# A state-space layer's first three weight tiles and two of its products, moved into the end of the layer before

### What is the reference?

```python
x = layernorm(x + attention(x))                      # layer 0
x = layernorm(x + ffn_of_argmax_blocks(x))           # layer 0
x = layernorm(x + mamba2(x))                         # layer 1, the state-space layer
x = layernorm(x + gated_ffn(x))                      # layer 1
# mamba2: 128 heads of 64, 8 groups, state 128, chunks of 128
proj = hidden @ in_proj_w.T                          # gate, x, B, C, dt
gate, xBC, dt = split(proj)
xBC  = silu(causal_conv4(xBC) + conv_b)
dt   = clip(softplus(dt + dt_bias), 0.001, 100)
dA   = dt * -(1..128);  cs = cumsum(dA) in each chunk
Y    = chunked scan of exp(cs differences), B, C, x*dt  + x*D
out  = groupwise_rmsnorm(Y * silu(gate)) * norm_w @ out_proj_w.T
```

### What does the change do?

The three ring buffers' loads, splits and semaphores move into layer 0. The loads are issued once the last attention's output product has freed the raw buffer; ScalarE makes the high parts at steps 5, 6 and 7 of the last stage, GpSimd the low parts behind them, into the place of the attention's `qT` and `kT` (layer 1 lays its own tiles round that place). TensorE computes `dh0` (12 matmuls) ahead of the last transposition, and `B0` (12 matmuls) behind it, into the banks in which layer 1 expects them; both need only tokens 0 to 511. In layer 1 the prologue raises the two banks' semaphores, computes `dh1`, then `B1` ahead of the transpositions of dt, and leaves out what was done. The first eight credits of the banks are given in another order, and the eight banks and the ring's semaphores are shared by both layers.

```diff
@@ -251,8 +251,13 @@
         vx = sb("vx", [P, TPB, NHKV, 3 * HD])
+        ahead["at"] = nc.sbuf_base
         qT = sb("qT", [P, GROUPS_OF_4, SEQ], F32R)
         kT = sb("kT", [P, 2, NHKV // 4, SEQ], F32R)
+        wh, wl = ahead["wh"], ahead["wl"] = [
+            nc.alloc_sbuf_tensor_at(name, [P, RING, KT * P], F32R, offset=ahead["at"] + n * RING * KT * P * 4)
+            for n, name in enumerate(("wh", "wl"))]
+        wraw = raw[:, 0:RING * KT * P].rearrange("p (r c) -> p r c", c=KT * P)
         sm = sb("sm", [P, 4, 3 * P])
@@ -287,7 +292,7 @@
         loaded = {n: sem(f"{n}_loaded") for n in ("x", "xT", "consts", "wqkv", "wo", "ffn", "dt")}
-        dt_high = sem("dt_high")
+        dt_high, dt_low = sem("dt_high"), sem("dt_low")
         prepared = sem("a_prepared")
@@ -458,6 +463,27 @@
                 transposes((b, "x2T", t), "v" if (b, t) == (BATCH - 1, 0) else "y", [keep["x"][:, b * TPB + t, k * P:(k + 1) * P] for k in range(KT)])
+
+            def first_steps():
+
+                pe.wait_ge(dt_low, 1)
+                pe.wait_ge(*bk.drained((1, "x2T", TPB - 1)))
+                lower = [[keep[x][:, k, 0:TOK // 2] for x in ("xh", "xl")] for k in range(KT)]
+                split_product("dh0", "h1", [(wdh[:, k, :], wdl[:, k, :], *lower[k]) for k in range(KT)])
+
+            def first_weights():
+                lower = [[keep[x][:, k, 0:TOK // 2] for x in ("xh", "xl")] for k in range(KT)]
+                pe.wait_ge(ahead["low"], 1)
+                split_product("B0", "s0", [(wh[:, 0, k * P:(k + 1) * P], wl[:, 0, k * P:(k + 1) * P], *lower[k])
+                                           for k in range(KT)])
+
+            def split_product(name, region, parts):
+
+                out = begin(name, region)
+                for k, (w_h, w_l, x_h, x_l) in enumerate(parts):
+                    nc.tensor.matmul(out, w_h, x_h, start=(k == 0), stop=False)
+                    nc.tensor.matmul(out, w_h, x_l, start=False, stop=False)
+                    nc.tensor.matmul(out, w_l, x_h, start=False, stop=(k == KT - 1))
 
@@ -520,8 +546,12 @@
                     rank(att, 1)
+                if b == BATCH - 1:
+                    first_steps()
                 if ffn is not None:
                     back(b, 1)
+                if b == BATCH - 1:
+                    first_weights()
 
@@ -545,6 +575,9 @@
             sp.dma_start(dt_bias, io["dt_bias"]).then_inc(loaded["dt"], 16)
+            sp.wait_ge(*bk.filled((BATCH - 1, "wo", 1)))
+            for n in range(RING):
+                sp.dma_start(wraw[:, n, :], io["win"][n:n + 1].rearrange("a p c -> p (a c)")).then_inc(ahead["loaded"][n], 16)
 
@@ -598,6 +631,10 @@
                         combine(nxt, *QKV[d - 1])
+                    if b == BATCH - 1 and 5 <= d < 5 + RING:
+                        pool.wait_ge(ahead["high"], d - 4)
+                        nc.gpsimd.tensor_tensor(wl[:, d - 5, :], wraw[:, d - 5, :], wh[:, d - 5, :].bitcast(F32),
+                                                ALU.subtract).then_inc(ahead["low"], 1)
                 if nxt is not None:
@@ -681,6 +718,9 @@
                         nc.scalar.activation(wdh, wdt, ACT.Copy).then_inc(dt_high, 1)
+                    if b == BATCH - 1 and 5 <= d < 5 + RING:
+                        act.wait_ge(ahead["loaded"][d - 5], 16)
+                        nc.scalar.activation(wh[:, d - 5, :], wraw[:, d - 5, :], ACT.Copy).then_inc(ahead["high"], 1)
                     if b == BATCH - 1 and d == 16:
@@ -852,7 +892,7 @@
                     dve.wait_ge(dt_high, 1)
-                    nc.vector.tensor_tensor(wdl, wdt, wdh.bitcast(F32), ALU.subtract)
+                    nc.vector.tensor_tensor(wdl, wdt, wdh.bitcast(F32), ALU.subtract).then_inc(dt_low, 1)
                     keep_low(b, 0)
@@ -908,6 +948,7 @@
 STAGED = 16
+RING = 3
 
@@ -989,11 +1030,11 @@
 
-        RING, TXS, XSS = 3, 3, 2
+        TXS, XSS = 3, 2
+        ahead = ssm["ahead"]
         wraw = raw[:, 0:RING * KT * P].rearrange("p (r c) -> p r c", c=KT * P)
         fraw = raw[:].rearrange("p (r c) -> p r c", r=2)
-        wh = sb("wh", [P, RING, KT * P], F32R)
-        wl = sb("wl", [P, RING, KT * P], F32R)
+        wh, wl = ahead["wh"], ahead["wl"]
         oraw = shared[:].rearrange("p (n c) -> p n c", c=HID)
@@ -1004,18 +1045,20 @@
         yt = sb("yt", [P, 2, HALF])
+        below = sb("below", [P, P])
+        rs = sb("rs", [P, 3, NT])
+        upper = sb("upper_stats", [P, NT // 2, 12])
+        sb("room", [P, (ahead["at"] - nc.sbuf_base) // 4])
+        sb("in_weights", [P, 2 * RING * KT * P])
         yg = sb("yg", [P, UNITS, TOK])
...
         ssq = sb("ssq", [P, TOK])
-        below = sb("below", [P, P])
-        rs = sb("rs", [P, 3, NT])
-        upper = sb("upper_stats", [P, NT // 2, 12])
         par = ssm["par"]
         ncs = ssm["ncs"][:].rearrange("p t h -> p (t h)")
-        ps = [ctx.enter_context(nc.psum_tensor(f"b_ps{k}", [P, BANK], F32)) for k in range(8)]
+        ps = ahead["ps"]
 
@@ -1080,10 +1123,10 @@
         rs_done = mid("rs_done", list(range(RSQRT_STEPS + 1)))
-        w_loaded = [sem(f"w_loaded{r}") for r in range(RING)]
+        w_loaded = ahead["loaded"]
         rows_loaded = [sem(f"rows_loaded{b}") for b in range(BATCH)]
-        w_hi = Signal(sem("w_hi"), SUBS)
-        w_lo = Signal(sem("w_lo"), SUBS, credit=RING)
+        w_hi = Signal(ahead["high"], SUBS)
+        w_lo = Signal(ahead["low"], SUBS, credit=RING)
         o_loaded = Signal(sem("o_loaded"), 1)
@@ -1154,10 +1197,7 @@
 
-            load_in(0, 0)
             sp.dma_start(par[:], io["par"]).then_inc(par_loaded, 16)
-            load_in(0, 1)
-            load_in(0, 2)
             sp.dma_start(ssm["rows"][:, :, SEQ:ROW], io["low"]).then_inc(padded, 16)
@@ -1202,7 +1242,7 @@
 
-            for k in (6, 7, 0, 1, 4, 5, 2, 3):
+            for k in (7, 1, 4, 5, 6, 0, 2, 3):
                 nc.scalar.activation(ssm["credit"][:, k:k + 1], cst("ident")[:, 0:1], ACT.Copy).then_inc(bk.free_t[k].sem, 1)
@@ -1397,8 +1437,6 @@
             bc_, h = conv_halves(-1), conv_halves(0)
-            for n in range(RING):
-                weights_hi(0, n)
             for k in range(2):
@@ -1494,7 +1532,7 @@
             nc.gpsimd.tensor_scalar(below[:], cst("tri"), 1.0, BIG, ALU.subtract, ALU.mult).then_inc(below_done, 1)
-            for n in range(5):
+            for n in range(RING, 5):
                 weights_lo(0, n)
@@ -1999,17 +2037,17 @@
             bc_, h = ([c[0] for c in conv_halves(j)] for j in (-1, 0))
-            for k in range(2):
-                name = f"dh{k}"
-                pe.wait_ge(*bk.freed(ph, name))
-                out = ps[bk.bank(ph, name)][:]
-                for n in range(KT):
-                    x_h, x_l = (keep[x][:, n, k * HALF:(k + 1) * HALF] for x in ("xh", "xl"))
-                    nc.tensor.matmul(out, wdh[:, n, :], x_h, start=(n == 0), stop=False)
-                    nc.tensor.matmul(out, wdh[:, n, :], x_l, start=False, stop=False)
-                    last = nc.tensor.matmul(out, wdl[:, n, :], x_h, start=False, stop=(n == KT - 1))
-                last.then_inc(*bk.full(ph, name))
-            in_half(ph, 0, 0, bc_[0])
+            for name in ("dh0", bc_[0]):
+                pe.sem_inc(bk.full_t[bk.bank(ph, name)].sem)
+            pe.wait_ge(*bk.freed(ph, "dh1"))
+            out = ps[bk.bank(ph, "dh1")][:]
+            for n in range(KT):
+                x_h, x_l = (keep[x][:, n, HALF:TOK] for x in ("xh", "xl"))
+                nc.tensor.matmul(out, wdh[:, n, :], x_h, start=(n == 0), stop=False)
+                nc.tensor.matmul(out, wdh[:, n, :], x_l, start=False, stop=False)
+                last = nc.tensor.matmul(out, wdl[:, n, :], x_h, start=False, stop=(n == KT - 1))
+            last.then_inc(*bk.full(ph, "dh1"))
+            in_half(ph, 0, 0, bc_[1])
             for t in range(NT):
@@ -2018,7 +2056,6 @@
                     last.then_inc(*bk.full(ph, name))
-            in_half(ph, 0, 0, bc_[1])
             in_half(ph, 0, 1, bc_[2])
```

More of the change, by code:

```diff
@@ L226, in dt_weights, with layer0 @@
     return wdt, shared[:, HID:HID + P], wdh, wdl
-def layer0(nc, sem, io, keep, shared, rounded, raw, cst):
+def layer0(nc, sem, io, keep, shared, rounded, raw, ahead, cst):
     with ExitStack() as ctx:
@@ L270, in layer0 @@
         mn = sb("mn", [P, 4, 2])
-        ps = [ctx.enter_context(nc.psum_tensor(f"a_ps{k}", [P, BANK], F32)) for k in range(8)]
+        ps = ahead["ps"]
         ra, rb = (res[:, n, :].rearrange("p (h d) -> p h d", d=HD) for n in range(2))
@@ L2449, in build @@
             rounded = c2.enter_context(nc.sbuf_tensor("q_or_out_rounded", [P, 4 * HID], F32R))
+            ahead = {"loaded": [c2.enter_context(nc.semaphore(f"w_loaded{r}")) for r in range(RING)],
+                     "high": c2.enter_context(nc.semaphore("w_hi")), "low": c2.enter_context(nc.semaphore("w_lo")),
+                     "ps": [c2.enter_context(nc.psum_tensor(f"ab_ps{k}", [P, BANK], F32)) for k in range(8)]}
```

(3 more changed lines are left out.)

### What does the profiler show before the change?

How to read it: one execution, slowest core, us unless ns; L and a number is a source line. 1 busy time by engine, 2 the same in 40 slices (tenths; PEclk the granted TensorE clock), 3 DMA queues, 4 the chain that set the end, 5 groups by cost and what they waited for, 6 DMA issues and landing times. The chain is left out here.

```text
span 2219.8 us, 38190 instructions
## 1 busy us (share of the span) xinstructions
PE 2105.7 (95%) x11176; PEld 1587.2 (72%) x11176; DVE 1578.0 (71%) x3197; ACT 1190.4 (54%) x2856; POOL 826.0 (37%) x698
## 2 busy tenths in 40 slices
PE   6899998998999999999999999999999999989998
PEld 4555555545777777877777787787787777767877
DVE  3566666565888599489589768948958967867345
ACT  3554545412676477377457546737736845653330
POOL 4452533311344145245325424514533542453230
PEclk9799999999999999999999999999999999999999
DMA  6000000002889587787867958769777795722101
GB/s 253 9 3 1 16 1 1 1 0 63 232 215 226 115 231 192 112 228 191 162 169 197 181 121 218 185 108 241 187 134 198 197 177 149 177 70 82 51 10 39
DMA packets 241908, 285.39 MB, mean 129 GB/s; under 512 B 9376, under 2 KB 210336, under 8 KB 241056
## 3 DMA queue, kind: packets, MB, share of 16 engines
q1 hardware_dynamic: 241696, 282.86, 52.2%
HBM read 280.20 MB, written 103.02 MB: 173 GB/s over the span
## 5 line engine op out<-in xcount | busy, mean ns | idle before, releaser
L1869 PE MATMUL b_ps<-xh_keep,wh 128*128 128x512 f32 x1152 | 459.1, 399 | 4.0 <-DVE yt L1615 2.1
L1871 PE MATMUL b_ps<-xh_keep,wl 128*128 128x512 f32 x1152 | 450.0, 391 | 0.0
L1870 PE MATMUL b_ps<-xl_keep,wh 128*128 128x512 f32 x1152 | 449.0, 390 | 0.0
L1454 POOL TENSOR_TENSOR wl<-raw_weights,wh 128x512 fp32r<-128x512 f32 x144 | 187.3, 1301 | 350.4 <-ACT wh L1215 348.7
L1568 DVE SCALAR_TENSOR_TENSOR xs<-b_ps,par,xs 128x510 f32<-128x510 f32 (+2 forms) x384 | 284.8, 742 | 44.6 <-ACT xs L1236 31.2
L1596 DVE TENSOR_TENSOR decayed<-b_ps,b_scores 128x384 f32<-128x384 f32 x512 | 266.8, 549 | 35.5 <-ACT b_ps L1265 20.2
L1264 ACT ACTIVATE b_ps<-rows,ncs 128x256 f32<-128x256 f32 x512 | 238.9, 467 | 85.5 <-DMA rows<-skewed_rows 51.5
L1869 PEld LDWEIGHTS b_ps<-xh_keep,wh 128*128 128x128 f32 x1152 | 217.1, 188 | 50.8 <-issue 3.9
L1871 PEld LDWEIGHTS b_ps<-xh_keep,wl 128*128 128x128 f32 x1152 | 216.5, 188 | 46.7
L1870 PEld LDWEIGHTS b_ps<-xl_keep,wh 128*128 128x128 f32 x1152 | 217.2, 189 | 42.8
L1475 POOL TENSOR_TENSOR ssq<-ssq,sq 128x512 f32<-128x512 f32 x112 | 144.4, 1289 | 211.3 <-ACT sq L1273 211.3
(11 more groups left out here) (259 smaller groups left out, 4095.1 us busy)
## 6 DMA issues: line engine op xcount, KB each, us to landing
rows<-skewed_rows SPq DMA_DIRECT2D x252, 384.0 KB, 4.1
skewed_rows<-sum_rows SPq DMA_DIRECT2D x63, 1024.0 KB, 11.6
raw_weights<-win_dram SPq DMA_DIRECT2D x144, 256.0 KB, 7.2
skewed_rows<-sum_rows SPq DMA_DIRECT2D x63, 512.0 KB, 13.4
qkv_or_out_weights<-wout_dram SPq DMA_DIRECT2D x8, 2048.0 KB, 16.0
w<-w_dram SPq DMA_DIRECT2D x2, 3584.0 KB, 23.1
raw_weights<-wgu_dram SPq DMA_DIRECT2D x11, 512.0 KB, 3.5
draw<-wd_dram SPq DMA_DIRECT2D x1, 2816.0 KB, 10.6
```

The lines of the kernel that those rows point to most:

```text
L1454: nc.gpsimd.tensor_tensor(wl[:, n % RING, :], wraw[:, n % RING, :], wh[:, n % RING, :].bitcast(F32), ALU.subtract).then_inc(w_lo.sem, 1)
L1869: nc.tensor.matmul(out, w_h, x_h, start=(k == 0), stop=False)
L1870: nc.tensor.matmul(out, w_h, x_l, start=False, stop=False)
L1871: last = nc.tensor.matmul(out, w_l, x_h, start=False, stop=(k == KT - 1))
```

### How long did it take before?

| what | us |
|---|---|
| time, median of 3 | 2222.38 |
| the profiled execution's own time | 2221.68 |
| its span | 2219.8 |
| TensorE busy in the span (95%) | 2105.7 |
| VectorE busy (71%) | 1578.0 |
| ScalarE busy (54%) | 1190.4 |
| GpSimd busy (37%) | 826.0 |

### What did the forecast say?

The prediction took TensorE's idle wait and halved clock at the seam to delay VectorE's chain, whose start sets the end. Gain 4.2 - 1.2 = 3.0 us, so 2219.4 us, range 2216.7 to 2222.4.

### Did it help?

The kernel needs nearly the same time, 0.22% less.

| | before | changed |
|---|---|---|
| time, median of 22 runs | 2222.6 us (2218.46 to 2232.33) | 2219.48 us (2212.3 to 2224.18) |
| ratio of the runs | | 0.9978, 95% interval 0.9968 to 0.9988 |
| span of the profiled execution | 2219.8 | 2212.8 |

The ratio is a gain of 4.9 us (2.7 to 7.1), the difference of the medians 3.1 us. The spans differ by 7.0 us, but 2.82 us of that lie ahead of the seam: VectorE starts its last layernorm write of layer 0 at 521.14 us before and at 518.32 us changed. So I count everything from that write (the seam is the stretch from there to the first products of layer 1).

What follows compares the result with a forecast made beforehand.

Steps and rivals of the forecast that it cites:

- The wait is filled and the clock stays full: Layer seam: dt's lower half (2.73 us) goes into TensorE's 4.55 us layernorm wait; only some 1.8 us idle left, clock full.
- 4.2 us for the start of VectorE's chain: Layer 1's start: dt's transpositions begin near 532.1 instead of 536.34, 4.2 us earlier, and VectorE's softplus and convolutions follow.
- 1.2 us given back at the sums of dA: Cumulative sums: TensorE waits about 4 us, its clock falls, VectorE's 2.5 us gap grows; 1.2 us charged.
- VectorE runs almost without a gap from there to the loop, so the rest shifts: From dt's transpositions to the loop: VectorE's start sets the end; the rest of the kernel only shifts.
- Slower by the low clock or GpSimd's splits: Low clock covers first products after the barrier and sums; splits delay last feed-forward's masks: 2224 us; slower by over 0.2%: 0.05.

### Why was the prediction right, and where it was off?

The prediction said 2219.4 us; 2219.48 us was measured, and the gain of 4.9 us by the ratio lies inside its range. That the two times agree to 0.1 us is luck: the gain forecast was 3.0 us, the medians differ by 3.1, the ratio says 4.9 (2.7 to 7.1), and one term of the sum was too small by 0.8 us.

Times in this part are counted in the profiles from the start of VectorE's last layernorm write in layer 0. They end at VectorE's first step on dt (it adds dt's bias) or at its first convolution step in the loop; "the gap" is VectorE's longest wait between the two. The main cause is TensorE's clock and one product at the seam. Before, TensorE sat idle for 4.55 us ahead of layer 0's last transposition, was granted 0.50 of its clock (1.2 GHz) between 525 and 530 us, and took 10.71 us for the 36 matmuls from layer 1's start to the transpositions of dt. Changed, 12 of them (dh0) stand in that wait, the clock stays at 1.00, and the 24 that layer 1 still has there take 5.55 us. That is 5.16 us: 2.73 for the twelve that are gone, 2.43 from the clock.

- **The wait is filled and the clock stays full: right.** The step on dt came after 15.91 us before and after 10.89 changed. With dh0 back in layer 1 and only B0 moved it came after 16.07 us, and the kernel stood at 1.0002 of the old time. With the kernel before and dh0's matmuls as mere filling of that wait, computed again later, it came after 13.65 us. With only the early loads and splits of the weight tiles kept it came after 15.98 us.
- **4.2 us for the start of VectorE's chain: mis-sized; 5.0 us were measured** (15.91 to 10.89). The term that was off is the start behind the barrier: I took the old 1.34 us between the last work of layer 0 and the first product of layer 1, so that layer 1 would start 5.5 us behind the start of the layernorm write. It was 0.60 us, and 4.63. B0's last matmul ended at 4.03 us, as forecast (4.1).
- **1.2 us given back at the sums of dA: right in mechanism and size.** TensorE waits 3.9 us for dA instead of 1.2, the clock falls (0.66 between 540 and 545 us), and the gap grows by 1.26 us, 2.54 to 3.80. With 12 throw-away matmuls in that wait the clock stayed at 1.00 and the gap was 2.54 again. That the size fits is luck: 1.2 was the middle between nothing and 2.5, not a reading.
- **VectorE runs almost without a gap from there to the loop, so the rest shifts: right up to the loop.** Its work up to the gap is 18.60 and 18.58 us; the loop is reached 3.59 us earlier (51.85 to 48.26). From the loop's start to the end the profiles have 1646.8 us before and 1646.2 changed. But over all eight kernels this stretch has 1644.9 to 1653.4 us in single profiles, so the profiles do not show how much of the 3.6 us gets through. The ratio says 4.9 us (2.7 to 7.1) for the whole change, which 3.6 us fits; that the rest only shifts is not shown closer than that.
- **Slower by the low clock or GpSimd's splits: did not come as a whole.** VectorE waited up to 8.5 us for GpSimd in the last feed-forward, but TensorE did not. With only the early loads and splits the kernel took 1.0014 of the old time (1.0000 to 1.0028), so a cost of them that the change pays too is not ruled out.

What the sum did not show is that the second half of the change, B0's product behind the last transposition, gives nothing that can be seen. With dh0 moved and B0 left in layer 1, the step on dt came after 10.98 us, against 10.89, and the whole time stood at the same ratio, 0.9978. The loop was reached after 45.59 us, against 48.26: 1.29 us of that is the smaller gap (2.51 us), 1.49 the chance encounter of VectorE and GpSimd told below. B0 ahead of the barrier holds it up by 1.37 us and in exchange fills TensorE's wait there (0.60 us instead of 2.00), which saves 1.46 us of low clock: the 24 matmuls take 5.55 instead of 7.01 us. And the change lets B1 take B0's place ahead of the transpositions of dt. With those put ahead of B1, the step on dt came after 8.17 us, the loop after 43.02, and the kernel stood at 0.9960 (0.9946 to 0.9974) of the old time. Whether that order needs B0 moved stays open, as no run has it with B0 in layer 1.

### What carries over to other kernels?

A wait of TensorE at a seam can cost twice: its own length, and slow products behind it (2.43 us here). Fill it with products whose operands are ready, even a part of it, and ask next what comes behind: TensorE that arrives early at the next wait for VectorE can pay there (1.26 us here). Order the work behind a seam by who waits for it: what the long chain of another engine needs goes first, products that only keep TensorE busy go behind it, where they fill the next wait.

### What did the runs show of the hardware?

**The clock behind a wait.** After waits of 4.55 us every profile shows the low clock. After two shorter ones, 1.8 and then 2.0 us with four transpositions between, both profiles show it for a part of the products (means of 0.66, and of 0.75 and 0.91); after 1.8 and 0.6 us with B0 between, none of three does. Ahead of the loop's second pair of scores TensorE waits 2.27 to 2.41 us in four profiles and 1.28 to 1.37 us in four: the low clock follows in the first four and in none of the others. The Trainium skill, page "TensorE: Matmul & The Clock Gate", Part 1, says that the monitor's window runs freely, so that the moment of the change differs from run to run. The traces agree that the same instructions do not always meet the same clock. The changed kernel, the one with dh0 alone moved and the one with filling in the wait for dA hold the same instructions in layer 0 up to the last transposition. Between 440 and 465 us TensorE's waits in them are the same, none over 0.82 us, yet the mean clock (third number from the end) is 0.93, 0.86 and 1.00:

```profile
440.00:465.00 25.00, 21.36 (x87) 11.78 (x88) 18.23 (x55) 3.84 (x8) 2.08 (x1) 0.93 0.09 32
440.00:465.00 25.00, 21.36 (x85) 11.96 (x84) 17.55 (x54) 4.33 (x9) 2.08 (x1) 0.86 0.09 32
440.00:465.00 25.00, 21.36 (x91) 10.99 (x91) 18.10 (x55) 3.84 (x8) 2.09 (x1) 1.00 0.10 32
```

Each kernel was profiled once, so what the clock did behind a wait is known for one execution of each; that such short waits always do the same is not shown. In the two profiles with a wait of 2.00 us the products behind it lost nearly the same: 1.55 us (7.01 against twice 2.73 for 24 matmuls) and 1.5 us (9.69 against three times 2.73 for 36).

**VectorE and GpSimd on one another's way.** From the end of VectorE's gap to the loop it took 13.50 to 13.56 us in four profiles and 14.80 to 15.83 in the other four. The difference starts with two steps of VectorE that read two operands from SBUF. The first fence is from the timeline of the changed kernel, the second from that of the one with filling in the wait for dA:

```profile
558.72 1.44 POOL L1542 TENSOR_TENSOR rows<-rows,below 128x256 f32<-128x256 f32 x2 [5.30 <-DMA rows<-sum_rows]
...
559.45 2.94 DVE L1616 SCALAR_TENSOR_TENSOR xs<-tx,xs 128x512 f32<-128x512 f32 x2
...
560.10 1.75 POOL L1492 TENSOR_TENSOR wl<-raw_weights,wh 128x512 fp32r<-128x512 f32 x1
```

```profile
557.71 1.91 POOL L1542 TENSOR_TENSOR rows<-rows,below 128x256 f32<-128x256 f32 x2 [5.41 <-DMA rows<-sum_rows]
...
558.34 0.68 DVE L1616 SCALAR_TENSOR_TENSOR xs<-tx,xs 128x512 f32<-128x512 f32 x1
...
559.18 0.98 DVE L1616 SCALAR_TENSOR_TENSOR xs<-tx,xs 128x512 f32<-128x512 f32 x1 [0.16 <-ACT tx L1292]
...
559.58 1.73 POOL L1492 TENSOR_TENSOR wl<-raw_weights,wh 128x512 fp32r<-128x512 f32 x1
```

The pair takes 2.94 us in the one and ends at 560.16 (1.82 us after its start) in the other. Where it is long, GpSimd's split is under way when the second step would start, and the step ends only behind it (562.39, the split 561.85); where it is short, the split starts at 559.58, after the second step has begun (559.18). In the four profiles with the long pair (2.82 to 2.94 us) TensorE's wait for the scores is the long one, and the low clock follows. The Trainium skill, page "SBUF — State Buffer", section "Who interferes with whom", says that an instruction of VectorE with two SBUF inputs contends with a GpSimd instruction that reads SBUF, and that the order of issue decides which of them blocks. The traces agree in that the instruction begun second is the one that gets longer. The split itself takes 1.75 and 1.73 us in the two, against 1.27 where it runs alone: in both it begins while a step of VectorE is under way, and in the long case it then holds up the next one. No run took GpSimd's work away, so this cause is read from the profiles, not tested; and which kernel hits it hangs on tenths of a microsecond in the order of arrival, so in a comparison of two kernels here I count it as chance.

**The start behind a barrier.** From ScalarE's first credit to TensorE's first product it took 1.03 us in both profiles in which TensorE had stood at the barrier behind an unfilled layernorm wait (before: 524.60 to 525.63; only the splits: 526.77 to 527.80), and 0.25 to 0.32 us in the other six. Why, stays open.
